# A flow stage whose neighbour sums move from GpSimd to TensorE, and a last batch of pooling in halves

**Profiler page.** One profiled execution on the slowest core, in us unless ns is written; L12 is line 12 of the kernel. 1 busy time (PEld: TensorE's weight loads), 2 busy tenths in 40 slices (PEclk: granted clock), 3 DMA queues, 4 the chain that ended last, 5 costly groups with the idle time before them and its releaser, 6 DMA issues.

```text
span 496.9 us, 7816 instructions
## 1 busy us (share of the span) xinstructions
PE 380.9 (77%) x2269; PEld 325.7 (66%) x2269; DVE 368.8 (74%) x877; ACT 221.3 (45%) x480; POOL 252.0 (51%) x236
## 2 busy tenths in 40 slices
PE   0768886514299999999999999998188949887740
PEld 0657775513188888888888888887144538786630
DVE  7897777599667777888878877785499553778740
ACT  3473433100034444444444544443165545799850
POOL 6997564036557677777766666753300051021221
PEclk9976669655589999999999999999579966899975
DMA  6465651100033222322322322230699200034444
GB/s 215 142 212 174 191 174 48 39 0 1 21 95 97 86 87 77 106 87 91 94 90 83 97 86 69 92 86 26 206 350 368 92 0 1 1 54 76 63 71 78
DMA packets 39544, 50.02 MB, mean 101 GB/s; under 512 B 6126, under 2 KB 33138, under 8 KB 39506
## 3 DMA queue, kind: packets, MB, share of 16 engines
q0 software_dynamic: 11040, 21.90, 17.3%
q1 hardware_dynamic: 24242, 23.43, 14.9%
q10 hardware_dynamic: 4224, 4.19, 2.6%
HBM read 28.49 MB, written 21.89 MB: 101 GB/s over the span
## 4 chain that ended last, share of the span: by engine, by line
PE 55%; DVE 18%; issue 12%; POOL 6%; ACT 4%; DMA 2%; SPq 1%; DVEq 0%; POOLq 0%; ACTq 0%
PE bank L865 30%; PE bank L862 5%; PE bank L826 4%; PE bank L856 3%; PE bank L881 3%; DVE lift L1441 2%; DVE flow L1192 2%; ACT scaled L761 2%; DVE pair L1188 2%; POOL x_lo L515 2%; POOL pair L518 2%; DVE flow L1097 2%; PE bank L1000 2%; DVE gu_lo L1101 2%; PE bank L805 1%
## 5 line engine op out<-in xcount | busy, mean ns | idle before, releaser
L567 POOL DMA_INDIRECT y_rows<-outs,slot_dst x71 | 71.9, 1013 | 50.5 <-issue 29.9
L547 POOL DMA_INDIRECT rows<-u_rows,slot_src x71 | 71.8, 1012 | 24.8 <-issue 19.8
L672 ACT ACTIVATE tanh<-gate 128x256 f32<-128x256 f32 x71 | 29.6, 417 | 99.8 <-DVE gate L1240 99.8
L865 PE MATMUL bank<-gu_hi,rowT_lo 128*128 x142 | 57.1, 402 | 0.0
L865 PE MATMUL bank<-gu_hi,rowT_hi 128*128 x142 | 56.6, 399 | 0.0
L865 PE MATMUL bank<-gu_lo,rowT_hi 128*128 x142 | 56.4, 397 | 0.0
L1240 DVE TENSOR_SCALAR gate<-bank 128x256 f32<-128x256 f32 x71 | 30.2, 425 | 23.9 <-PE bank L865 23.7
L657 ACT ACTIVATE rowT_hi<-bank 128x256 fp32r<-128x256 f32 x71 | 27.0, 380 | 40.0 <-PE bank L856 40.0
L587 POOL DMA_DIRECT2D out<-ffn_sum x8 | 12.2, 1528 | 63.4 <-DVE ffn_sum L1450 63.4
L1258 DVE TENSOR_TENSOR actT_lo<-bank,actT_hi 128x256 fp32r<-128x256 f32 x71 | 30.1, 425 | 15.5 <-ACT actT_hi L677 15.1
L865 PE MATMUL bank<-dn_lo,actT_hi 128*128 x142 | 40.2, 283 | 0.0
(11 more groups left out here) (267 smaller groups left out, 1139.9 us busy)
## 6 DMA issues: line engine op xcount, KB each, us to landing
picks<-y_rows SPq DMA_DIRECT2D x16, 512.0 KB, 8.0
X<-in_x SPq DMA_DIRECT2D x8, 512.0 KB, 5.4
raw_gu<-in_L_ffn_gate_up_proj SPq DMA_DIRECT2D x8, 512.0 KB, 4.1
u_rows<-flow ACTq DMA_DIRECT2D x8, 512.0 KB, 2.9
out<-X SPq DMA_DIRECT2D x8, 512.0 KB, 7.6
out<-ffn_sum POOLq DMA_DIRECT2D x8, 512.0 KB, 5.8
raw_dn<-in_L_ffn_down_proj SPq DMA_DIRECT2D x8, 256.0 KB, 4.9
rows<-u_rows,slot_src POOLq DMA_INDIRECT x71, 2.8
```

Source lines behind the costliest of these rows:

```text
L547: pool.indirect_dma_start(out=rows[:, s, :], out_offset=None, in_=u_rows, in_offset=bass.IndirectOffsetOnAxis(ap=slot_src[:, n:n + 1], axi ...
L567: pool.indirect_dma_start(out=y_rows, out_offset=bass.IndirectOffsetOnAxis(ap=slot_dst[:, m:m + 1], axis=0), in_=outs[:, m % UNROLL, :], i ...
L672: a.activation(tanh[:, s % 2], gate[:, s % 2], ACT.Tanh, scale=ALPHA).then_inc(tanh_ready, 1)
L865: mm = pe.matmul(acc, left[:, part, :], right[:, ds(expert), part, :].rearrange("p e f -> p (e f)"), start=False, stop=(part == parts - 1 ...
```

**Timings so far.**

| | us |
|---|---|
| three runs | 499.57, 501.81, 503.17 |
| their median | 501.81 |
| profiled execution | 498.88 |
| its span, first to last instruction | 496.9 |
| PE, DVE, ACT, POOL busy in the span | 380.9, 368.8, 221.3, 252.0 |
| mean granted TensorE clock | 0.855 |

**Computes.**

```
cond:  du  = zX * lap_x(x) + zY * lap_y(x) + zR * x * (1 - x)       # per batch, reflecting ends
       lap_x: x[.., f-1] - 2 x[.., f] + x[.., f+1]   along the 256 features
       lap_y: x[t-1, ..] - 2 x[t, ..] + x[t+1, ..]   along the 512 tokens
ffn:   logits = du @ router_weight (8 experts); top 2, softmax of the two
       per token and expert: gate/up products, clipped gate * sigmoid, down product; weighted sum
x  =   x + ffn
cond2: scores = tanh(x @ W1 + b1) @ v; per batch a mask (prefix, postfix or all others, by itok_B)
       pooled = softmax(masked scores) @ x / count
ffn2:  fp8-rounded pooled @ fp8-rounded kernel, scaled, to bf16, + bias
out =  x + ffn2
```

**Modification.** In the flow stage POOL does no arithmetic any more. The neighbour sums are made by PE: x_hi and x_lo get one more column at each end, filled with the reflected neighbour (on ACT and DVE), and an identity matrix SELF multiplies the tiles shifted by 0 and by 2 columns into two PSUM banks, eight matmuls of 512 columns a batch. DVE reads the sums from there in two halves. DVE also makes x_lo (of batch n+1, within step n) and the low part of the down weights. The pair sums take the banks of the second vertical pair, so the vertical banks are single and wait for u of batch n-1. The logits have two banks, and the routing products wait for the copy of the batch before the last. The memory that the pair sums had stays in place for the later tile is_q.

At the end of pooling, batch 7 goes by halves of two tiles from the scaling on. The output of batch 7 is not accumulated in HBM: DVE adds the result to x in SBUF and SP stores each half once. DVE's order is changed so that the reciprocals of batch 7 come ahead of the rounding of batch 6. The waits on the stores of x are one semaphore instead of eight.

The diff, without the declarations of semaphores, with its indentation reduced:

```diff
 TB = S // P
+LAST_B, HALF = B - 1, S // P // 2
...
         sb = memory(a)
-        x_hi = sb("x_hi", [P, 2, TB, H], F32R)
-        x_lo = sb("x_lo", [P, 2, TB, H], F32R)
+        x_hi = sb("x_hi", [P, 2, TB, H + 2], F32R)
+        x_lo = sb("x_lo", [P, 2, TB, H + 2], F32R)
         flow = sb("flow", [P, 2, TB, H])
-        pair = sb("pair", [P, TB, H])
+        is_q_home = sb("is_q_home", [P, TB, H])
...
         diff_f = uT[:].rearrange("p k s -> p (k s)")[:, 0:5 * P].rearrange("p (m c) -> p m c", c=P)
-        diff = sb("diff", [P, 5, P], F32R)
+        diff = sb("diff", [P, 6, P], F32R)
...
-        is_q = pair[:].rearrange("p t h -> p (t h)").bitcast(BF16).rearrange("p (d g n) -> p d g n", d=2, g=GT)
+        is_q = is_q_home[:].rearrange("p t h -> p (t h)").bitcast(BF16).rearrange("p (d g n) -> p d g n", d=2, g=GT)
...
 ZX, ZY, ZR, ZRN, SLOPE = range(5)
-lap = [[bank[0], bank[1]], [bank[2], bank[3]]]
+lap = [bank[0], bank[1]]
+pair = [bank[2], bank[3]]
+SELF = 5
 uT_bank = [bank[4], bank[5]]
-logit_bank = bank[6][:, 0:TB * E].rearrange("p (t e) -> p t e", e=E)
+logit_bank = [bank[6 + s][:, 0:TB * E].rearrange("p (t e) -> p t e", e=E) for s in range(2)]
...
         load_y(n)
-    for n in range(B):
+    for n in range(LAST_B):
         sp.wait_ge(mixed, n + 1)
-        sp.dma_start(out_v[n], X[:, n * TB:(n + 1) * TB, 0:H]).then_inc(begun[n], 16)
+        sp.dma_start(out_v[n], X[:, n * TB:(n + 1) * TB, 0:H]).then_inc(begun, 16)
+    for h in range(2):
+        own = slice(h * HALF, (h + 1) * HALF)
+        sp.wait_ge(half_result, h + 1)
+        sp.dma_start(out_v[LAST_B][:, own], X[:, LAST_B * TB:(LAST_B + 1) * TB, 0:H][:, own]).then_inc(half_stored, 16)
+    sp.wait_ge(half_stored, 32)
...
-    def step_a(n, s, k):
-        xn = X[:, ds(n * TB, TB), :]
-        pool.wait_ge(x_hi_ready, n + 1)
-        pool.tensor_tensor(x_lo[:, s], xn[:, :, 0:H], x_hi[:, s].bitcast(F32),
-                           ALU.subtract).then_inc(x_lo_ready, 1)
-        wait_count(pool, flow_step, 2 * n)
-        pool.tensor_tensor(pair[:, :, 1:H - 1], xn[:, :, 0:H - 2], xn[:, :, 2:H],
-                           ALU.add).then_inc(pair_ready, 1)
-        pool.tensor_tensor(pair[:, :, 0:H:H - 1], xn[:, :, 1:H - 1:H - 3], xn[:, :, 1:H - 1:H - 3],
-                           ALU.add).then_inc(pair_ready, 1)
-        pool.wait_ge(hi_ready, 2 * n + 2)
-        pool.tensor_tensor(dn_lo[:, ds(n)].rearrange("p e k h -> p (e k) h"), raw_dn[:, s],
-                           dn_hi[:, ds(n)].bitcast(F32).rearrange("p e k h -> p (e k) h"),
-                           ALU.subtract).then_inc(dn_used, 1)
-    straight(B, 2, step_a)
...
         pool.wait_ge(ffn_sum_ready, n + 1)
-        pool.wait_ge(begun[n], 16)
+        pool.wait_ge(begun, 16 * LAST_B)
...
         spread_gaps(n)
-    for n in range(B):
+    for n in range(LAST_B):
...
     for s in range(2):
-        pool.wait_ge(result_stored[s], 16 * (B // 2))
+        pool.wait_ge(result_stored[s], 16 * len(range(s, LAST_B, 2)))
...
         wait_count(a, lap_ready, 2 * (n - 1))
-        a.activation(x_hi[:, s], X[:, ds(n * TB, TB), 0:H], ACT.Copy).then_inc(x_hi_ready, 1)
+        xn = X[:, ds(n * TB, TB), 0:H]
+        a.activation(x_hi[:, s, :, 1:H + 1], xn, ACT.Copy)
+        a.activation(x_hi[:, s, :, 0:H + 2:H + 1], xn[:, :, 1:H - 1:H - 3], ACT.Copy).then_inc(x_hi_ready, 1)
...
+    def pool_out_halves():
+        a.wait_ge(norm_ready, LAST_B + 1)
+        a.wait_ge(lifted, LAST_B)
+        for h in range(2):
+            own = slice(h * HALF, (h + 1) * HALF)
+            for j in range(h * HALF, (h + 1) * HALF):
+                a.wait_ge(pool_psum, TB * LAST_B + j + 1)
+                a.activation(pooled[:, j, :], bank[4 - j % 2][:, 0:H], ACT.Copy,
+                             scale=norm[:, LAST_B % 2, j:j + 1]).then_inc(pooled_ready, 1)
+            a.wait_ge(pooled_ready, TB * LAST_B + (h + 1) * HALF)
+            a.activation(scaled[:, own], pooled[:, own], ACT.Copy, scale=scales[:, 3:4]).then_inc(half_scaled, 1)
+    def half_out(h):
+        own = slice(h * HALF, (h + 1) * HALF)
+        a.wait_ge(half_turned, h + 1)
+        wait_count(a, ffn_psum, 2 * LAST_B)
+        a.activation(quantT[:, :, h * HALF * P:(h + 1) * HALF * P],
+                     bank[5 - 5 * h][:, 0:S // 2].bitcast(BF16).rearrange("p (k n) -> p k n", k=KH),
+                     ACT.Copy).then_inc(half_quantT, 1)
+        a.wait_ge(half_ffn, h + 1)
+        a.activation(ffn[:, LAST_B % 2, own, :], bank[6 + h][:].rearrange("p (t f) -> p t f", f=F),
+                     ACT.Copy, scale=scales[:, 2:3]).then_inc(half_ffn_out, 1)
     exponents(0)
-    for n in range(B + 2):
-        if n + 1 < B:
-            exponents(n + 1)
+    for n in range(LAST_B):
+        exponents(n + 1)
...
             ffn_out(n - 2)
-        if n < B:
-            pool_out(n)
-        if 1 <= n <= B:
+        pool_out(n)
+        if n >= 1:
             turned_quant(n - 1)
+    ffn_out(LAST_B - 2)
+    pool_out_halves()
+    turned_quant(LAST_B - 1)
+    ffn_out(LAST_B - 1)
+    a.wait_ge(ffn_sum_ready, LAST_B - 1)
+    for h in range(2):
+        half_out(h)
...
         pe.wait_ge(x_lo_ready, n + 1)
-        wait_count(pe, u_ready, n - 1)
+        wait_count(pe, pair_read, n)
+        for g in range(2):
+            into = pair[g][:].rearrange("p (t h) -> p t h", h=H)
+            tiles = slice(2 * g, 2 * g + 2)
+            for half in (x_hi, x_lo):
+                pe.matmul(into, diff[:, SELF], half[:, s, tiles, 0:H], start=(half is x_hi), stop=False)
+                mm = pe.matmul(into, diff[:, SELF], half[:, s, tiles, 2:H + 2], start=False, stop=(half is x_lo))
+            mm.then_inc(pair_psum, 1)
+        wait_count(pe, u_ready, n)
...
             both, one, into, source = ((AFTER, BEFORE, 1, 0), (BEFORE, AFTER, 0, 3))[g]
-            pe.matmul(lap[s][g][:], diff[:, both], x_hi[:, s, 1:3, :], start=True, stop=False)
+            pe.matmul(lap[g][:], diff[:, both], x_hi[:, s, 1:3, 1:H + 1], start=True, stop=False)
             for half in (x_hi, x_lo):
-                pe.matmul(lap[s][g][:, into * H:(into + 1) * H], diff[:, one], half[:, s, source, :],
+                pe.matmul(lap[g][:, into * H:(into + 1) * H], diff[:, one], half[:, s, source, 1:H + 1],
...
                 for t in range(2):
-                    pe.matmul(lap[s][g][:, t * H:(t + 1) * H], diff[:, own[t]], half[:, s, 2 * g + t, :],
+                    pe.matmul(lap[g][:, t * H:(t + 1) * H], diff[:, own[t]], half[:, s, 2 * g + t, 1:H + 1],
                               start=False, stop=False)
-            mm = pe.matmul(lap[s][g][:], diff[:, both], x_lo[:, s, 1:3, :], start=False, stop=True)
+            mm = pe.matmul(lap[g][:], diff[:, both], x_lo[:, s, 1:3, 1:H + 1], start=False, stop=True)
...
     def route(n, s, k):
-        wait_count(pe, logits_ready, n)
+        wait_count(pe, logits_ready, n - 1)
...
             for half in range(KH):
-                mm = pe.matmul(logit_bank[:, t, :], uT[:, half, t * P:(t + 1) * P], router_sb[:, half, :],
+                mm = pe.matmul(logit_bank[n % 2][:, t, :], uT[:, half, t * P:(t + 1) * P], router_sb[:, half, :],
...
     pe.wait_ge(pool_const, N_CONST_A)
-    pe.wait_ge(matrix_ready, 1)
+    pe.wait_ge(matrix_ready, 2)
...
     pe.wait_ge(tables, DECAY_CLEAR)
+    def half_fed(h):
+        pe.wait_ge(half_quant, h + 1)
+        if h == 0:
+            pe.wait_ge(quantT_ready, LAST_B)
+        qT = bank[5 - 5 * h][:].bitcast(BF16)
+        for half in range(KH):
+            for i in range(HALF):
+                mm = pe.transpose(qT[:, (half * HALF + i) * P:(half * HALF + i + 1) * P],
+                                  quant[:, LAST_B % 2, h * HALF + i, half * P:(half + 1) * P], ident_b[:])
+        mm.then_inc(half_turned, 1)
+        pe.wait_ge(half_quantT, h + 1)
+        pe.wait_ge(ffn_ready, 2 * LAST_B)
+        for i in range(HALF):
+            t = h * HALF + i
+            for half in range(KH):
+                mm = pe.matmul(bank[6 + h][:, i * F:(i + 1) * F],
+                               quantT[:, half, t * P:(t + 1) * P], k_quant[:, half, :],
+                               start=(half == 0), stop=(half == KH - 1))
+        mm.then_inc(half_ffn, 1)
...
     exponents(1, kind_of(1))
-    for n in range(B + 2):
-        if n < B:
-            sums_of(n)
+    for n in range(B):
+        sums_of(n)
...
             feed_forward(n - 2)
-        if n < B:
-            pool_of(n)
-        if 1 <= n <= B:
+        pool_of(n)
+        if n >= 1:
...
             exponents(n + 2, kind_of(n + 2))
+    feed_forward(LAST_B - 1)
+    for h in range(2):
+        half_fed(h)
...
     dve.wait_ge(diff_step, DIFF_STEPS)
-    dve.tensor_copy(diff[:], diff_f).then_inc(matrix_ready, 1)
+    dve.tensor_copy(diff[:, 0:5], diff_f).then_inc(matrix_ready, 1)
     dve.wait_ge(pool_const, N_CONST_A)
+    dve.tensor_copy(diff[:, SELF], ident[:]).then_inc(matrix_ready, 1)
...
+    def x_low(n):
```

(89 more changed lines are left out.)

**Forecast.** POOL was taken to bound the first three batches, then a DVE-PE ring through the one logits bank. 498.88 - 12.8 (flow stage) - 5.7 (tail) = 480.4, plus 2.93 to the runs' median: 483; range 479 to 488, with rivals 478 to 492.

**After the run.** Run time went down by 3.3%.

The changed kernel takes 480.29 us (median of four executions, 479.32 to 481.00) beside 500.69 for the kernel before on the same chip (494.11 to 503.17); the ratio is 0.967, 95% interval 0.957 to 0.976. The forecast was 483. Ratios here leave disturbed executions out, so they can differ from the quotient of two medians. The profiled execution took 479.32 us, its span is 477.4.

A forecast was written before the change was run, and what follows sets the result against it.

The forecast's parts named there:

- the ring through the logits bank: Flow stage before the change, from the fourth batch: routing products wait for the logits copy in a DVE-PE loop, 10.37 us a batch.
- DVE's pace: Flow stage after the change: DVE sets the batch time, 8.80 us, 7.20 in the first batches; chance 0.70.
- the sign that I gave for PE's pace: Flow stage: if DVE waits for the vertical matmuls, PE decides the batch time.
- 3 us of such lateness cost nothing: Flow stage: PE, some 2 us late where its clock falls, has 8.8 - 5.7 = 3 us free per batch.
- my 75.1: Flow stage: forecast start in us of batch 7's vertical sums on DVE, 9.4 earlier than 84.46.
- The rival at PE's pace: Flow stage: clock falls every batch, PE needs about 11.0 us, 8 us lost, 491 total; chance 0.14, shared with an unchanged ring.
- The drain: From batch 7's vertical sums to the last top index: 8.3 us instead of 11.7, 3.4 saved.
- Flow stage: Whole flow stage, to the last top index: -12.8 us, range -11.4 to -13.8.
- Move as a block: Routing and expert stages after the flow stage: they shift together; the sum gave them no change of their own.
- The end of pooling: Tail of the kernel: -5.7 us, range -1 to -7; a rival with no gain there had chance 0.08.
- a quicker store at 3.4: Last store: SP's plain half-size store takes 2.5 us with its wait instead of 5.9, saving 3.4 (1.0 to 3.9).
- DVE's last addition: End of pooling: DVE ends at 484.0 us instead of 486.3, saving 2.3 (0 to 3.2).

The follow-up runs named there:

- the doubled low part: Changed kernel with the subtraction for x_lo made a second time on DVE, into a tile nobody reads at that time; 483.05 us in one execution.
- the kernel with the filler: Changed kernel with shifted sums ahead of routing products, plus four unread matmuls ahead of each of the last two routing products; median 473.55 us, ratio 0.955.
- the reordered one: Changed kernel with PE making the shifted sums of batch n ahead of the routing products of batch n-2; median 477.14 us, ratio 0.960.

**Why the prediction was right, point by point.**

The time was right, within 0.6%, but three terms were off, and that their errors nearly cancel is luck: on the profile's count 480.4 + 3.8 (flow stage) - 1.6 (end) - 3.3 (elsewhere) = 479.3.

**The bounds now.** POOL in the first batches and the ring through the logits bank from the fourth on: right, and shown by taking the bank away and by giving it alone.

**DVE's pace.** 8.80 was 8.50 and 7.20 was 6.9, and DVE's pace is a floor: with the doubled low part every full batch took 8.50 and all of the 1.13 us that it adds. But it is not what held the changed kernel. The chain stays on PE and ACT through the stage, PE does not wait for DVE after its first shifted sums, and DVE waits for L, which is the sign that I gave for PE's pace. What failed is the step "3 us of such lateness cost nothing". It set S + L alone against a batch. Routing, transposes and the copies' wait take their share of the same 8.5 us: at 2.4 GHz PE's turn is the 8.0 that I had worked out myself (8.02), so PE recovers 0.5 us a batch from a fall that costs 1.5. The first of the three falls was free (8.55); the later ones show as 1.11 and 1.66 us of waiting on DVE. At DVE's pace D(7) comes at 73.9 (73.89 in the kernel with the filler, which starts as the changed one does); it came at 76.55, and my 75.1 is near it because a pace 0.3 us too long stood in for PE's lateness.

**The rival at PE's pace** was right on the path and wrong on the price: the level fell in some batches and came back in each. The Trainium skill (TensorE: Matmul & The Clock Gate, HAM oscillation — how this bites in real kernels) tells it of a kernel whose bursts are shorter than the waits between them, a condition that the prediction left out. Here PE was busy for 7.61 to 8.64 us a batch around waits of 0.89 and was granted 1.00 in one batch and 0.80 to 0.82 in three, so the clock was not lost in every turn. Between D(0) and D(7) the changed kernel took 58.3 us, 2.7 more than the reordered one at 1.00 (55.6), not the 8 of that rival.

**The drain.** The term was 3.4 and measured 1.1; this is the largest error within the flow stage. I took PE's path as 7.0 to 8.7, but R(6), which waits for its own copies, stands ahead of T(7) and so of R(7), and R(7) ran at 1.2 GHz, 3.56 us. With the clock held the drain took 8.35, the 8.3 I had entered. Flow stage: -9.0, outside my -11.4 to -13.8.

**"Move as a block"** held to 0.02 us up to the experts. Of the 3.3 us behind that, which the sum put at nothing, 2.1 go with the clock granted ahead of the first scaling (0.53 and 0.64). The 1.4 in the expert stage fit a granted clock of 0.91 instead of 0.90, with PE busy 1.3 us less, but nothing was run to test that.

**The end of pooling.** -5.7 measured -7.3, just outside its range (-1 to -7), and by another mechanism. I priced a quicker store at 3.4; SP's two stores landed a median 3.6 us after their issue, not 2.5. What counts is which store is POOL's last. Before, batch 7's was issued 19.03 us after the scaling of batch 6 and batch 6's 14.09 after it; now batch 6's is the last, at 11.98: 4.9 for the store that is gone, 2.1 for batch 6 being earlier, 0.2 for the remainder. DVE's last addition (2.97 earlier, I said 2.3) is off the path. What fills the time from the landing of POOL's last store to the end is not shown, and that a plain store in place of batch 6's, too, would shorten the end was not tried.

**What to carry to other kernels.**

Ask of a large change which of its lines breaks the wait on the chain, and price that line alone: here a second bank and its wait, four lines, gave the flow stage's whole gain. The moved arithmetic changed which engine was full, and paid only where PE's order was changed too (last top index 83.63 at best, 82.24 with the filler, beside 85.59 for the bank alone). When a wait cannot be avoided, try wide matmuls in it: in the drain they kept PE's clock. And look at the order before the sum of the work: D(3) to D(7) fell by 2.7 us by reordering PE's work and by 1.0 when a part of it was left out. For the end of a kernel, follow each queue to its own end: the last to finish need not be the last to start.

**What was not expected of the hardware.**

- One POOL subtraction of 1.28 us held a DVE copy of 8 columns until it ended (1.11 us instead of 0.17), and one of 1.80 us lay over the start of a DVE subtraction of 1024 elements, which took 2.31 instead of 1.22. The Trainium skill (Trainium Architecture — The Big Picture, What this means for kernel authors) calls the port pair that the two engines share an exclusive lock, not a split of bandwidth; the rows agree.
- Work taken from PE was lost again in the clock, in the one execution of that kernel: without half of the shifted sums PE was busy for 8.00 and 8.54 us in two batches that had cost it 7.91 and 8.64. Work given to it was paid for: with eight matmuls more the drain's granted clock was 0.95 instead of 0.73, and it was 1.2 us shorter.
- After the issue of POOL's last accumulating transfer the span went on for 10 us, though no data moved in the last 3.5 us of the changed kernel.
